# Two attention stages of a vision tower on one core: head pairs in layer 1, wide score matmuls in layer 2, and a causal mask added on VectorE

## The chip, the cores and the metric

The kernel runs on one core of a Trainium2 chip. The metric is the time of one execution on the device in microseconds (us). Engines are named as the profile names them: PE is TensorE (PEld its weight loads), DVE is VectorE, ACT is ScalarE, POOL is GpSimd, and SP is SyncE, which here only issues DMAs.

## The reference

The reference is a whole image tower: patch embedding, four layers of attention and feed-forward, batch 32, 64 tokens an image, width 256, 16 heads of 16 channels. Two of its parts matter here. Layer 1 is a differential attention: each head has two score maps with a causal mask, and the second is subtracted with a learned weight.

```
s1 = jnp.einsum('bhqd,bhkd->bhqk', q1, k1) * scale
s2 = jnp.einsum('bhqd,bhkd->bhqk', q2, k2) * scale
s1 = jnp.where(causal, neg, s1)
s2 = jnp.where(causal, neg, s2)
a1 = jax.nn.softmax(s1, axis=-1)
a2 = jax.nn.softmax(s2, axis=-1)
...
attn = a1 - lam.astype(dtype)[None, :, None, None] * a2
out = jnp.einsum('bhqk,bhkd->bhqd', attn, v)
```

Layer 2 is a linear attention. Over 64 tokens its prefix sums are the same as scores without softmax, with everything after the query's own position set to zero, times the values, divided by the row sum.

```
q_phi = jax.nn.elu(q) + 1.0
k_phi = jax.nn.elu(k) + 1.0
kv = k_phi[..., :, None] * v[..., None, :]
kv_prefix = jnp.cumsum(kv, axis=1)
k_prefix = jnp.cumsum(k_phi, axis=1)
num = jnp.einsum('bthd,bthdm->bthm', q_phi, kv_prefix)
denom = jnp.sum(q_phi * k_prefix, axis=-1, keepdims=True)
attn = num / (denom + 1e-06)
```

## The kernel before

The 2048 tokens are 16 tiles of 128, so a tile holds two images (`b` is 0 or 1 in the code). Each stage of a layer is a block in which every engine has its own list of instructions, written out by hand, and the engines meet only through counting semaphores (`wait_ge`, `then_inc`). The order within an engine is the order of the code.

`attend` serves layer 0 and layer 1. In layer 1 a unit is half the heads of a tile: 8 heads with two maps each, 16 maps of 64 by 64 for either image; there are 32 units. In one unit

- POOL (`mask_keys`, L410) writes `km`, the keys four times over, each copy with only one head's channels left;
- PE fills the score bank `pS`: in layer 1 two bfloat16 matmuls against an identity put the causal mask there (L438), and `scores` (L446) adds 16 float32 matmuls on top;
- DVE (`centre`) takes the row maximum (L489) and subtracts it into `probs` (L493), in layer 0 after adding the positional term in the bank (L487);
- ACT takes the exponential (L524); PE transposes it in 8 matmuls (`turn`, L455); ACT copies that to `pt` (L529);
- PE multiplies with the values (`context`, L467): 32 matmuls, one for a map and an image, each on 64 rows and 64 columns of the array, 17 moving columns (16 channels and a one for the row sum);
- DVE (`take`) takes the reciprocal of the row sums (L500) and scales (L502), and POOL (`finish`, L1668 to L1672) combines the two maps and, in every second unit, adds a bias into `h` (L1670).

The lists run ahead of each other: PE does `scores(u+1)`, `turn(u)`, `context(u-1)`; DVE does `centre(u+1)`, `take(u-1)`; POOL does `mask_keys(u+2)`, `finish(u-1)`. There are two buffers of everything.

`linear_mix_attend` does the same for layer 2 in 16 tiles. POOL writes `km` in two instructions (L2251); `scores` (L2271) has 16 matmuls with the masked keys as weights (128 columns) and 64 moving query columns; DVE multiplies the bank by the 0/1 triangle `seen` into `at` (L2303); `context` (L2286) has 16 matmuls of 128 rows, each for a pair of heads at once. For that, SP moves the values into `vb` by DMA (L2241): keys of one head in the upper 64 partitions, of its partner in the lower, with zeros elsewhere that POOL writes once (L2255). DVE then divides (L2311 to L2315). A tensor `a2_x` has the name `a_x` in the profile, and constants begin with `all_`.

A float32 matmul is two MATMUL records in the trace, with a weight load each; a transpose is one.

Of the kernel before, what the change touches and what calls it, by code (L numbers as in the profile page):

```python
# [22 lines left out]
ALU = mybir.AluOpType  # L23
ACT = mybir.ActivationFunctionType
AX = mybir.AxisListType.X

P = 128
# [92 lines left out]
def bc(ap, shape):  # L120
    return ap.broadcast_to(shape)
# [1363 lines left out]
QCH = 4  # L1485


def diff_attention_project(nc, D, K, h, qk, v):


# [133 lines left out]
def diff_attention(nc, D, K, h):  # L1624

    units = 2 * TILES
    with Stage(nc, "a1") as S:
# [30 lines left out]
        with Stage(nc, "a1h") as H:  # L1658
            qk, v = H.sb("qk", [P, 2 * QCH, TOKENS]), H.sb("v", [P, TILES, HEADS, WITH_SUM])
            diff_attention_project(nc, D, K, h, qk, v)  # L1660
            with Stage(nc, "a1m") as M:
                signed = M.sem("signed")

                def finish(pool, u, cx):

                    t, side = u // 2, u % 2
                    maps = cx.rearrange("p (a j) d -> p a j d", j=2)
                    pool.tensor_tensor(maps[:, :, 1], maps[:, :, 1], bc(sign[:, 8 * side:8 * side + 8].unsqueeze(2), [P, 8, HD]), ALU.mult).then_inc(signed, 1)  # L1668
                    if side:
# [4 lines left out]
                attend(nc, K, M, units, None, 0, lambda u: qk[:, u % 2 * 2:u % 2 * 2 + 2, u // 2 * P:u // 2 * P + P],  # L1674
                       lambda u: qk[:, QCH + u % 2 * 2:QCH + u % 2 * 2 + 2, u // 2 * P:u // 2 * P + P], lambda u, a: v[:, u // 2, u % 2 * 8 + a // 2],
                       K["causal_bf16"][:], None, finish, None)
# [535 lines left out]
def linear_mix_attend(nc, D, K, phi, v, ctx):  # L2212

    ring = 3
    with Stage(nc, "a2") as S:  # L2220
        seen = S.sb("seen", [P, SEQ])
        km = S.sb("km", [P, 2, KC, 2, 4, SEQ])
        at = S.sb("at", [P, 2, 2, KC, 2, 2, SEQ])
        vb = S.sb("vb", [P, ring, 2, 2, 8, HD + 1])
        den = S.sb("den", [P, 2, HEADS])
        pS = [S.ps(f"pS{s}", [P, 2, KC, 2, 2, SEQ]) for s in TWO]
        pC = [S.ps(f"pC{s}", [P, HEADS, HD + 1]) for s in TWO]
        v_in = [S.sem(f"v_in{n}") for n in range(ring)]
        loaded, cleared, km_ready, scored, at_ready, ctx_made, shifted, inverted, ctx_taken = (
            S.sem(n) for n in ("loaded", "cleared", "km_ready", "scored", "at_ready", "ctx_made", "shifted", "inverted", "ctx_taken"))  # L2230
        with nc.Block() as block:
            @block.sync
            def _(sp):
                sp.dma_start(seen[:], D["seen"]).then_inc(loaded, 16)
                sp.wait_ge(cleared, 1)
                for t in range(TILES):
                    if t >= ring:
                        sp.wait_ge(ctx_made, t - ring + 1)
                    for b in TWO:
                        for j in TWO:  # L2240
                            sp.dma_start(vb[64 * j:64 * j + 64, t % ring, b, j], v[64 * b:64 * b + 64, t, 8 * j:8 * j + 8]).then_inc(v_in[t % ring], 16)  # L2241

            @block.gpsimd
            def _(pool):
                def mask_keys(t):

                    if t >= 2:
                        pool.wait_ge(scored, t - 1)
                    for c in range(KC):
                        keys = phi[:, 2 + c, t * P:(t + 1) * P].rearrange("p (b k) -> p b k", b=2)  # L2250
                        pool.tensor_tensor(km[:, t % 2, c], bc(keys.unsqueeze(2), [P, 2, 4, SEQ]), bc(K["own_four_1"][:].unsqueeze(1).unsqueeze(3), [P, 2, 4, SEQ]),  # L2251
                                           ALU.mult).then_inc(km_ready, 1)

                mask_keys(0)
                pool.memset(vb[:], 0.0).then_inc(cleared, 1)  # L2255
                for t in range(1, TILES):
                    mask_keys(t)

            @block.tensor
            def _(pe):  # L2260
                def scores(t):
                    s = t % 2
                    pe.wait_ge(km_ready, 2 * t + 2)
                    if t >= 2:
                        pe.wait_ge(at_ready, t - 1)
                    for c in range(KC):
                        for l in TWO:
                            for b in TWO:
                                for r in TWO:
                                    rows = slice(64 * r, 64 * r + 64)  # L2270
                                    mm = pe.matmul(pS[s][:, r, c, l, b], km[rows, s, c, b, 2 * l:2 * l + 2].rearrange("p j k -> p (j k)"),  # L2271
                                                   phi[rows, c, t * P + 64 * b:t * P + 64 * b + 64], start=True, stop=True, skip_group_check=True)
                    mm.then_inc(scored, 1)

                def context(t):
                    s = t % 2
                    pe.wait_ge(at_ready, t + 1)
                    pe.wait_ge(v_in[t % ring], (t // ring + 1) * 64)
                    if t >= 2:
                        pe.wait_ge(ctx_taken, t - 1)  # L2280
                    for r in TWO:
                        for c in range(KC):
                            for l in TWO:
                                pair = 4 * c + 2 * r + l
# [12 lines left out]
            def _(dve):  # L2297
                def under_diagonal(t):
                    s = t % 2
                    dve.wait_ge(scored, t + 1)  # L2300
                    if t >= 2:
                        dve.wait_ge(ctx_made, t - 1)
                    dve.tensor_tensor(at[:, s].rearrange("p r c l b q -> p (r c l b) q"), pS[s].rearrange("p r c l b q -> p (r c l b) q"),  # L2303
                                      bc(seen[:].unsqueeze(1), [P, HEADS, SEQ]), ALU.mult).then_inc(at_ready, 1)
# [1020 lines left out]
def rows_of(w):  # L3325

    k, n = w.shape
    return w.reshape(k // P, P, n).transpose(1, 0, 2)
# [23 lines left out]
def host_layout(a):  # L3352
# [46 lines left out]
    halves = np.arange(DIM).reshape(8, 2, HD).transpose(1, 0, 2).reshape(DIM)  # L3399
    d["a2_wv"] = rows_of(wv[halves].T)  # L3400
# [36 lines left out]
```

## Time and profile before

| what | us |
|---|---|
| three timed executions | 2689.38, 2696.82, 2697.5 (median 2696.82) |
| profiled execution, its time | 2688.31 |
| profiled execution, its span | 2686.5 |
| layer 1's attention stage, from the first POOL mask to the last POOL add | 715.6 to 871.9 |
| layer 2's attention stage, from the first POOL mask to the last DVE scaling | 1187.9 to 1278.1 |

The span goes from the first to the last instruction of the core; the execution's own time holds another 1.8 us around it. The stages lie one behind the other, so what is won in a stage shows in the whole time. In a row of instructions the last number but one is the time that the engine was busy, the last the mean of one in ns; an "idle" entry names what ended the engine's wait.

### The profile page before, as it was taken

What the parts mean: (1) busy time and instruction counts of PE and PEld (TensorE: products, weight loads), DVE (VectorE), ACT (ScalarE), POOL (GpSimd) and SP (SyncE); (2) the same over time, 40 slices, a digit from 0 to 9 for tenths busy, and PEclk for the clock granted to TensorE, in tenths of its full rate; (3) what the DMA queues carried; (4) which work ended last, traced back from release to release, by engine and by line L of the source; (5) the groups of instructions that cost most, each with busy time, mean ns of one, the idle gap of its engine ahead of it and who ended that gap; (6) DMA issues with size and microseconds to landing.
All of it is one profiled execution on the core that took longest, in us unless ns stands there. A gap on an engine that the chain in (4) does not pass through costs nothing. (4 is left out here: it accounts for less than half of the span.)

```text
span 2686.5 us, 43346 instructions
## 1 busy us (share of the span) xinstructions
PE 2108.2 (78%) x16112; PEld 1710.6 (64%) x16112; DVE 1267.6 (47%) x2467; ACT 760.8 (28%) x1523; POOL 685.2 (26%) x573
## 2 busy tenths in 40 slices
PE   6869899959899336689659999954899977773877
PEld 5548778844587224559539999942788866532565
DVE  2238525546666795453433434342111125456637
ACT  0323445410144101140434444420222223112212
POOL 0014160050265111043121212004312236006821
PEclk9989899989999668885659999965899988886979
DMA  4386432230000000001010000021322111000000
GB/s 139 92 258 188 164 140 69 64 106 1 1 3 3 6 0 14 10 11 24 5 63 17 30 17 0 0 84 66 131 86 101 66 67 47 32 2 0 0 12 32
DMA packets 75218, 144.63 MB, mean 54 GB/s; under 512 B 12861, under 2 KB 51402, under 8 KB 71114
## 3 DMA queue, kind: packets, MB, share of 16 engines
q1 hardware_dynamic: 63690, 120.72, 14.0%
q0 software_dynamic: 6144, 16.79, 1.9%
q10 hardware_dynamic: 5248, 5.24, 0.6%
q8 instruction: 94, 1.54, 0.2%
q14 instruction: 42, 0.34, 0.0%
HBM read 92.51 MB, written 47.97 MB: 52 GB/s over the span
## 5 line engine op out<-in xcount | busy, mean ns | idle before, releaser
L700 DVE TENSOR_TENSOR a2m_hid_lo<-a2m_act_out,a2m_hid_hi 128x512 fp32r<-128x512 f32 x128 | 88.3, 751 | 175.3 <-ACT a2m_hid_hi L688 175.3
L575 PE MATMUL a2m_pY<-a2m_w_hi,a2m_hid_hi 128*128 128x256 f32 x512 | 145.2, 284 | 0.5
L576 PE MATMUL a2m_pY<-a2m_w_lo,a2m_hid_hi 128*128 128x256 f32 x512 | 144.9, 283 | 0.0
L577 PE MATMUL a2m_pY<-a2m_w_hi,a2m_hid_lo 128*128 128x256 f32 x512 | 144.9, 283 | 0.0
L683 ACT ACTIVATE a2m_act_out<-a2m_pH,a2m_b_now 128x512 f32<-128x512 f32 x128 | 87.0, 689 | 200.0 <-PE a2m_pH L577 195.3
L2604 PE MATMUL se_pY<-se_w,se_hid 128*128 128x256 f32 x640 | 138.8, 379 | 0.0
L2627 DVE COPY se_yr<-se_pY 128x256 f32<-128x256 f32 x40 | 17.0, 425 | 244.4 <-PE se_pY L2604 244.4
L2604 PEld LDWEIGHTS se_pY<-se_w,se_hid 128*128 128x128 f32 x640 | 121.4, 190 | 16.3
L575 PE MATMUL a2m_pH<-a2m_x_hi,a2m_w_hi 128*128 128x512 f32 x256 | 100.9, 394 | 15.8 <-POOL a2m_w_lo L634 15.8
L632 POOL TENSOR_TENSOR a2m_w_hi<-a2m_w,all_one 128x2048 fp32r<-128x2048 f32 x8 | 28.8, 3600 | 291.6 <-PE a2m_pY L577 223.6
L576 PE MATMUL a2m_pH<-a2m_x_lo,a2m_w_hi 128*128 128x512 f32 x256 | 100.6, 393 | 0.0
L575 PEld LDWEIGHTS a2m_pY<-a2m_w_hi,a2m_hid_hi 128*128 128x128 f32 x512 | 98.2, 192 | 3.6 <-issue 2.9
L577 PE MATMUL a2m_pH<-a2m_x_hi,a2m_w_lo 128*128 128x512 f32 x256 | 100.3, 392 | 0.0
L576 PEld LDWEIGHTS a2m_pY<-a2m_w_lo,a2m_hid_hi 128*128 128x128 f32 x512 | 98.2, 192 | 0.7
L577 PEld LDWEIGHTS a2m_pY<-a2m_w_hi,a2m_hid_lo 128*128 128x128 f32 x512 | 98.2, 192 | 0.0
L2640 ACT ACTIVATE se_hid<-se_pH,se_b_now 128x320 f32<-128x320 f32 x128 | 67.6, 528 | 78.0 <-PE se_pH L577 78.0
L410 POOL TENSOR_TENSOR a1m_km<-a1h_qk,all_own_four 128x1024 f32<-128x1024 f32 x32 | 60.4, 1893 | 112.2 <-POOLq L1515 112.2
L575 PE MATMUL se_pH<-se_x_hi,se_w_hi 128*128 128x320 f32 x256 | 83.2, 325 | 4.7 <-POOL se_w_lo L2572 4.7
L714 DVE SCALAR_TENSOR_TENSOR all_h<-a2m_pY,b_cw,all_h 128x256 f32<-128x256 f32 x128 | 58.0, 481 | 53.4 <-PE a2m_pY L577 53.0
L576 PE MATMUL se_pH<-se_x_lo,se_w_hi 128*128 128x320 f32 x256 | 82.4, 322 | 0.0
L577 PE MATMUL se_pH<-se_x_hi,se_w_lo 128*128 128x320 f32 x256 | 82.1, 321 | 0.0
L843 PE MATMUL te_pH<-te_xt,te_w_now 128*128 128x128 f32 x624 | 77.2, 277 | 0.4 <-ACT te_xt L937 0.4
(643 smaller groups left out, 5498.8 us busy)
## 6 DMA issues: line engine op xcount, KB each, us to landing
a_rel_dram<-a0p_rel SPq DMA_DIRECT2D x128, 128.0 KB, 2.4
se_w<-in_f_w SPq DMA_DIRECT2D x16, 1024.0 KB, 6.4
a0m_base<-a_rel_dram SPq DMA_DIRECT2D x64, 128.0 KB, 3.4
a0m_rel<-a_rel_dram SPq DMA_DIRECT2D x16, 512.0 KB, 4.6
f0w_w<-in_f_w SPq DMA_DIRECT2D x2, 4096.0 KB, 17.8
a2m_w<-in_a_w SPq DMA_DIRECT2D x8, 1024.0 KB, 4.8
tok_xt<-in_tok_x SPq DMA_DIRECT2D x16, 384.0 KB, 3.1
f_x_slots<-f2n_zero SPq DMA_DIRECT2D x8, 640.0 KB, 7.3
```

The lines of the kernel that those rows point to most:

```text
L410: pool.tensor_tensor(km[:, u % 2], bc(keys(u).unsqueeze(2), [P, 2, 4, P]), bc(K["own_four"][:].unsqueeze(1).unsqueeze(3), [P, 2, 4, P]), A ...
L575: pe.matmul(out, a[0], b[0], start=n == 0, stop=False)
L576: pe.matmul(out, a[0], b[1], start=False, stop=False)
L577: mm = pe.matmul(out, a[1], b[0], start=False, stop=n == last)
L632: pool.tensor_tensor(w_hi[:, s], w[:, s], bc(K["one"][:], [P, WIDTH]), ALU.mult).then_inc(hi_ready[s], 1)
L683: act.activation(act_out[:, n], pH[n][:], func, bias=b1_now[:, s, n:n + 1]).then_inc(pre_taken[n], 1)
L700: dve.tensor_tensor(hid_lo[:, g % 2, n], act_out[:, n], hid_hi[:, g % 2, n].bitcast(F32), ALU.subtract).then_inc(low_made[n], 1)
L714: dve.scalar_tensor_tensor(acc[:, tile], pY[t][:], cw[:, bass.ts(e * TILES + tile, 1)], acc[:, tile], ALU.mult, ALU.add).then_inc(y_taken[ ...
L843: mm = pe.matmul(pH[s][:, f], w1_now[:, s, c, f * P:(f + 1) * P], xt[:, s, c], start=c == 0, stop=c == KC - 1)
L2604: mm = pe.matmul(pY[r % 2][:], hid[:, s, f, n * P:(n + 1) * P], w2[:, s, f], start=f == 0, stop=f == FC - 1)
L2627: dve.tensor_copy(yr[:, s, n], pY[r % 2][:]).then_inc(y_taken[r % 2], 1)
L2640: act.activation(hid[:, s, f, g * HALF:(g + 1) * HALF], pH[k % 4][:], ACT.Silu, bias=b1_now[:, s, f:f + 1]).then_inc(pre_taken[k % 4], 1)
```

## The change

Layer 1 leaves `attend` for a function of its own, `attend_pairs`; layer 0 stays with `attend`. In `attend_pairs` the score bank lies query by key (not two maps side by side), so that one score matmul has four heads and 256 moving columns and a transposed block holds a pair of maps. The mask matmuls are gone; DVE adds `causal` in the score bank before it takes the maximum. The context multiplies a pair of maps at once, 128 rows by 64 columns, against values that SP lays out in `vb` with zeros.

Layer 2 goes the other way in its context: it uses one matmul for a head and an image, and takes `v` where it is, so `vb`, its DMAs and its zeros are gone there. Its scores mask the queries and not the keys: the weights are 64 key columns, and the moving side has 256 columns.

```diff
+def attend_pairs(nc, K, S, units, queries, keys, values, of_base, finish):
...
+    vb = S.sb("vb", [P, ring, 2, 2, 8, WITH_SUM])
...
+            def load_values(u):
+                if u >= ring:
+                    sp.wait_ge(context_made, u - ring + 1)
+                for b in TWO:
+                    for j in TWO:
+                        sp.dma_start(vb[64 * j:64 * j + 64, u % ring, b, j], values(u, j)[64 * b:64 * b + 64]).then_inc(v_in[u % ring], 16)
...
+            mask_keys(0)
+            pool.memset(vb[:], 0.0).then_inc(cleared, 1)
+            mask_keys(1)
+            for u in range(units):
+                if u + 2 < units:
+                    mask_keys(u + 2)
+                if u:
+                    pool.wait_ge(context_taken, u)
+                    finish(pool, u - 1, cx[:, (u - 1) % 2]).then_inc(finished, 1)
...
+                for c in TWO:
+                    for b in TWO:
+                        images = slice(64 * b, 64 * b + 64)
+                        for r in TWO:
+                            rows = slice(64 * r, 64 * r + 64)
+                            heads = slice(8 * r + 4 * c, 8 * r + 4 * c + 4)
+                            mm = pe.matmul(pS[s][images, heads], queries(u)[rows, c, images], km[rows, s, c, :, images],
+                                           start=True, stop=True, skip_group_check=True)
...
+                for g in range(8):
+                    for b in TWO:
+                        images = slice(64 * b, 64 * b + 64)
+                        mm = pe.matmul(pC[s][images, 2 * g:2 * g + 2], pt[:, s, g, images], vb[:, u % ring, b, :, g],
+                                       start=True, stop=True, skip_group_check=True)
...
+                dve.tensor_tensor(pS[s][:], pS[s][:], bc(of_base.unsqueeze(1), [P, HEADS, SEQ]), ALU.add).then_inc(based, 1)
+                dve.wait_ge(based, u + 1)
+                dve.tensor_reduce(mx[:, s], pS[s][:], AX, ALU.max).then_inc(max_ready, 1)
...
-                attend(nc, K, M, units, None, 0, lambda u: qk[:, u % 2 * 2:u % 2 * 2 + 2, u // 2 * P:u // 2 * P + P],
...
+                attend_pairs(nc, K, M, units, lambda u: qk[:, u % 2 * 2:u % 2 * 2 + 2, u // 2 * P:u // 2 * P + P],
...
+                    pool.tensor_tensor(qm[:, t % 2], bc(phi[:, 0:2, t * P:(t + 1) * P].unsqueeze(2), [P, KC, 4, P]),
+                                       bc(K["own_four_1"][:].unsqueeze(1).unsqueeze(3), [P, KC, 4, P]), ALU.mult).then_inc(qm_ready, 1)
...
-                                    mm = pe.matmul(pS[s][:, r, c, l, b], km[rows, s, c, b, 2 * l:2 * l + 2].rearrange("p j k -> p (j k)"),
-                                                   phi[rows, c, t * P + 64 * b:t * P + 64 * b + 64], start=True, stop=True, skip_group_check=True)
+                                mm = pe.matmul(pS[s][images, r, c], phi[rows, 2 + c, t * P + 64 * b:t * P + 64 * b + 64], qm[rows, s, c, :, images],
+                                               start=True, stop=True, skip_group_check=True)
...
-                                    mm = pe.matmul(pC[s][64 * b:64 * b + 64, 2 * pair:2 * pair + 2], at[:, s, r, c, l, b], vb[:, t % ring, b, :, pair],
-                                                   start=True, stop=True, skip_group_check=True)
+                                    mm = pe.matmul(pC[s][images, head], at[images, s, r, c, n], v[images, t, head], start=True, stop=True, skip_group_check=True)
```

In the rows below, a line holds what an engine runs in order: the source line, the operation, what is written and read, the shape of the result, and how many there are. First PE in the first units of layer 1's stage, before (`a1m_pS0` and `a1m_pS1` are the two score banks, `a1m_pC0` a context bank, `all_causal_bf16` the mask):

```order
L455 MATMUL a1m_pT<-all_ident,a1m_probs 128x128 x8
L438 MATMUL a1m_pS0<-all_causal_bf16,all_ident_bf16 128x512 x2
L446 MATMUL a1m_pS0<-a1m_km,a1h_qk 64x2x64 x16
L455 MATMUL a1m_pT<-all_ident,a1m_probs 128x128 x8
L467 MATMUL a1m_pC0<-a1h_v,a1m_pt 64x17 x32
```

and now, at the same place:

```order
L1568 MATMUL a1m_pT<-all_ident,a1m_probs 128x128 x8
L1559 MATMUL a1m_pS0<-a1m_km,a1h_qk 64x256 x8
L1568 MATMUL a1m_pT<-all_ident,a1m_probs 128x128 x8
L1580 MATMUL a1m_pC0<-a1m_vb,a1m_pt 64x34 x16
L1559 MATMUL a1m_pS1<-a1m_km,a1h_qk 64x256 x8
```

The two mask matmuls of a unit are gone, its scores and its context have half as many matmuls with twice the columns, and the order of the blocks is the same.

Next DVE in the third unit of that stage, before and now:

```order
L489 TENSOR_REDUCE a1m_mx<-a1m_pS0 128x16
L493 TENSOR_TENSOR a1m_probs<-a1m_pS0,a1m_mx 128x1024
L500 RECIPROCAL a1m_rinv<-a1m_pC0 128x16
L502 TENSOR_TENSOR a1m_cx<-a1m_pC0,a1m_rinv 128x256
L489 TENSOR_REDUCE a1m_mx<-a1m_pS1 128x16
```

```order
L1599 TENSOR_TENSOR a1m_pS0<-a1m_pS0,all_causal 128x1024
L1601 TENSOR_REDUCE a1m_mx<-a1m_pS0 128x16
L1605 TENSOR_TENSOR a1m_probs<-a1m_pS0,a1m_mx 128x1024
L1612 RECIPROCAL a1m_rinv<-a1m_pC0 128x16
L1614 TENSOR_TENSOR a1m_cx<-a1m_pC0,a1m_rinv 128x256
```

One addition over 1024 elements stands ahead of each unit's maximum; nothing else moved on DVE.

Last PE at the start of layer 2's attention stage (`a2_pS`, `a2_pC` are its score and context banks), before and now:

```order
L2271 MATMUL a2_pS0<-b2b_phi,a2_km 128x64 x16
L2271 MATMUL a2_pS1<-b2b_phi,a2_km 128x64 x16
L2286 MATMUL a2_pC0<-a2_vb,a2_at 64x34 x16
L2271 MATMUL a2_pS0<-b2b_phi,a2_km 128x64 x16
L2286 MATMUL a2_pC1<-a2_vb,a2_at 64x34 x16
```

```order
L2402 MATMUL a2_pS0<-a2_qm,b2b_phi 64x256 x8
L2402 MATMUL a2_pS1<-a2_qm,b2b_phi 64x256 x8
L2417 MATMUL a2_pC0<-b2b_v,a2_at 64x17 x32
L2402 MATMUL a2_pS0<-a2_qm,b2b_phi 64x256 x8
L2417 MATMUL a2_pC1<-b2b_v,a2_at 64x17 x32
```

The scores have half as many matmuls with four times the moving columns, the context twice as many with half the columns, and the order of the blocks is the same.

## Rows read from the trace of the kernel before

**Rows 1.** The page: busy time of each engine, its share of the span, instructions.

```profile
PE 2108.2 (78%) x16112; PEld 1710.6 (64%) x16112; DVE 1267.6 (47%) x2467; ACT 760.8 (28%) x1523; POOL 685.2 (26%) x573
```

**Rows 2.** Engine busy time by stretch: layer 0, layer 1, layer 2.

```profile
core 0: us, PE busy (x) PEld busy (x) DVE busy (x) ACT busy (x) POOL busy (x), PEclk, DMA share, GB/s
215.00:260.00 45.00, 45.00 (x991) 39.98 (x989) 40.75 (x54) 18.63 (x26) 22.52 (x19) 1.00 0.69 207
740.00:860.00 120.00, 120.00 (x2792) 99.25 (x2791) 82.54 (x106) 56.54 (x80) 78.37 (x91) 1.00 0.01 3
1187.90:1278.20 90.30, 87.19 (x1024) 84.32 (x1024) 33.25 (x64) 0.00 (x0) 33.92 (x33) 0.50 0.11 27
```

**Rows 3.** Timeline of one unit of layer 1: start us, busy us, engine, line.

```profile
783.37 0.60 PE L438 MATMUL a1m_pS<-all_causal_bf,all_ident_bf 128*128 128x512 bf16 x2
...
783.77 0.42 DVE L502 TENSOR_TENSOR a1m_cx<-a1m_pC,a1m_rinv 128x256 f32<-128x256 f32 x1
...
783.90 1.10 PE L446 MATMUL a1m_pS<-a1m_km,a1h_qk 64*64 64x128 f32 x32
784.28 0.40 POOL L1668 TENSOR_TENSOR a1m_cx<-a1m_cx,a_sign 128x128 f32<-128x128 f32 x1 [1.21 <-DVE a1m_cx L502]
...
784.93 1.09 PE L455 MATMUL a1m_pT<-all_ident,a1m_probs 128*128 128x128 f32 x8
785.07 1.23 DVE L489 TENSOR_REDUCE a1m_mx<-a1m_pS 128x16 f32<-128x1024 f32 x1 [0.88 <-PE a1m_pS L446]
...
785.96 2.04 PE L467 MATMUL a1m_pC<-a1h_v,a1m_pt 64*64 64x17 f32 x64
786.07 1.08 ACT L529 ACTIVATE a1m_pt<-a1m_pT 128x512 f32<-128x512 f32 x2 [1.92 <-PE a1m_pT L455]
...
787.93 0.61 PE L438 MATMUL a1m_pS<-all_causal_bf,all_ident_bf 128*128 128x512 bf16 x2
```

**Rows 4.** Timeline of layer 0's attention, where 256 columns move in its projection, PE.

```profile
109.90 2.08 PE L355 MATMUL a0p_pR<-a0p_emb,a_qk 64*32 64x256 f32 x64
```

**Rows 5.** Timeline of one tile of layer 0's attention: DVE and ACT.

```profile
228.55 1.23 DVE L487 TENSOR_TENSOR a0m_pS<-a0m_pS,a0m_base 128x1024 f32<-128x1024 f32 x1 [0.32 <-PE a0m_pS L446]
...
229.82 1.22 DVE L489 TENSOR_REDUCE a0m_mx<-a0m_pS 128x16 f32<-128x1024 f32 x1
...
231.15 1.23 DVE L493 TENSOR_TENSOR a0m_probs<-a0m_pS,a0m_mx 128x1024 f32<-128x1024 f32 x1
...
232.29 0.25 DVE L500 RECIPROCAL a0m_rinv<-a0m_pC 128x16 f32<-128x16 f32 x1
232.41 1.06 ACT L524 ACTIVATE a0m_probs<-a0m_probs 128x1024 f32<-128x1024 f32 x1 [1.78 <-DVE a0m_probs L493]
...
232.57 0.42 DVE L502 TENSOR_TENSOR a0m_cx<-a0m_pC,a0m_rinv 128x256 f32<-128x256 f32 x1
...
232.91 0.42 DVE L555 BATCH_NORM_STATS2 all_stats<-all_h 128x6 f32<-128x256 f32 x1
```

**Rows 6.** Timeline of POOL in a unit of layer 1 with the bias addition.

```profile
779.71 0.40 POOL L1668 TENSOR_TENSOR a1m_cx<-a1m_cx,a_sign 128x128 f32<-128x128 f32 x1 [1.78 <-DVE a1m_cx L502]
...
781.17 1.89 POOL L410 TENSOR_TENSOR a1m_km<-a1h_qk,all_own_four 128x1024 f32<-128x1024 f32 x1
```

**Rows 7.** Timeline of the last contexts of layer 1, PE's weight loads.

```profile
862.89 6.59 PEld L467 LDWEIGHTS a1m_pC<-a1h_v,a1m_pt 64*64 64x64 f32 x128 [0.17 <-issue]
```

**Rows 8.** Timeline of layer 2's attention: its start, and one tile.

```profile
1189.86 1.46 POOL L2255 MEMSET a_vb<- 128x1632 f32 x1
1189.97 6.90 PEld L2271 LDWEIGHTS a_pS<-b2b_phi,a_km 64*128 64x128 f32 x64 [7.93 <-POOL a_km L2251]
...
1202.46 1.79 PEld L2286 LDWEIGHTS a_pC<-a_vb,a_at 128*64 128x64 f32 x32
...
1202.58 1.23 DVE L2303 TENSOR_TENSOR a_at<-a_pS,a_seen 128x1024 f32<-128x1024 f32 x1 [2.69 <-PE a_pS L2271]
...
1204.32 3.49 PEld L2271 LDWEIGHTS a_pS<-b2b_phi,a_km 64*128 64x128 f32 x32
```

More of the change, by code:

```diff
@@ L1672, in finish @@
                     return pool.tensor_tensor(ctx[:, t, side * P:(side + 1) * P].rearrange("p (a d) -> p a d", d=HD), maps[:, :, 0], maps[:, :, 1], ALU.add)
-                attend(nc, K, M, units, None, 0, lambda u: qk[:, u % 2 * 2:u % 2 * 2 + 2, u // 2 * P:u // 2 * P + P],
-                       lambda u: qk[:, QCH + u % 2 * 2:QCH + u % 2 * 2 + 2, u // 2 * P:u // 2 * P + P], lambda u, a: v[:, u // 2, u % 2 * 8 + a // 2],
-                       K["causal_bf16"][:], None, finish, None)
+                attend_pairs(nc, K, M, units, lambda u: qk[:, u % 2 * 2:u % 2 * 2 + 2, u // 2 * P:u // 2 * P + P],
+                             lambda u: qk[:, QCH + u % 2 * 2:QCH + u % 2 * 2 + 2, u // 2 * P:u // 2 * P + P],
+                             lambda u, j: v[:, u // 2, u % 2 * 8:u % 2 * 8 + 8], K["causal"][:, 0], finish)
         with Stage(nc, "a1n") as N:
@@ L2212, in linear_mix_attend @@
 def linear_mix_attend(nc, D, K, phi, v, ctx):
-    ring = 3
     with Stage(nc, "a2") as S:
         seen = S.sb("seen", [P, SEQ])
-        km = S.sb("km", [P, 2, KC, 2, 4, SEQ])
-        at = S.sb("at", [P, 2, 2, KC, 2, 2, SEQ])
-        vb = S.sb("vb", [P, ring, 2, 2, 8, HD + 1])
+        qm = S.sb("qm", [P, 2, KC, 4, P])
+        at = S.sb("at", [P, 2, 2, KC, 4, SEQ])
         den = S.sb("den", [P, 2, HEADS])
-        pS = [S.ps(f"pS{s}", [P, 2, KC, 2, 2, SEQ]) for s in TWO]
+        pS = [S.ps(f"pS{s}", [P, 2, KC, 4, SEQ]) for s in TWO]
         pC = [S.ps(f"pC{s}", [P, HEADS, HD + 1]) for s in TWO]
-        v_in = [S.sem(f"v_in{n}") for n in range(ring)]
-        loaded, cleared, km_ready, scored, at_ready, ctx_made, shifted, inverted, ctx_taken = (
-            S.sem(n) for n in ("loaded", "cleared", "km_ready", "scored", "at_ready", "ctx_made", "shifted", "inverted", "ctx_taken"))
+        loaded, qm_ready, scored, at_ready, ctx_made, shifted, inverted, ctx_taken = (
+            S.sem(n) for n in ("loaded", "qm_ready", "scored", "at_ready", "ctx_made", "shifted", "inverted", "ctx_taken"))
         with nc.Block() as block:
@@ L2234, in _ @@
                 sp.dma_start(seen[:], D["seen"]).then_inc(loaded, 16)
[L2235 to L2241, printed above, removed]
             @block.gpsimd
             def _(pool):
-                def mask_keys(t):
+                for t in range(TILES):
                     if t >= 2:
                         pool.wait_ge(scored, t - 1)
[L2249 to L2257, printed above, removed]
+                    pool.tensor_tensor(qm[:, t % 2], bc(phi[:, 0:2, t * P:(t + 1) * P].unsqueeze(2), [P, KC, 4, P]),
+                                       bc(K["own_four_1"][:].unsqueeze(1).unsqueeze(3), [P, KC, 4, P]), ALU.mult).then_inc(qm_ready, 1)
             @block.tensor
@@ L2262, in scores @@
                     s = t % 2
-                    pe.wait_ge(km_ready, 2 * t + 2)
+                    pe.wait_ge(qm_ready, t + 1)
                     if t >= 2:
@@ L2266, in scores @@
                     for c in range(KC):
[L2267 to L2270, printed above, removed]
-                                    mm = pe.matmul(pS[s][:, r, c, l, b], km[rows, s, c, b, 2 * l:2 * l + 2].rearrange("p j k -> p (j k)"),
-                                                   phi[rows, c, t * P + 64 * b:t * P + 64 * b + 64], start=True, stop=True, skip_group_check=True)
+                        for b in TWO:
+                            images = slice(64 * b, 64 * b + 64)
+                            for r in TWO:
+                                rows = slice(64 * r, 64 * r + 64)
+                                mm = pe.matmul(pS[s][images, r, c], phi[rows, 2 + c, t * P + 64 * b:t * P + 64 * b + 64], qm[rows, s, c, :, images],
+                                               start=True, stop=True, skip_group_check=True)
                     mm.then_inc(scored, 1)
@@ L2282, in context @@
                         for c in range(KC):
-                            for l in TWO:
-                                pair = 4 * c + 2 * r + l
+                            for n in range(4):
+                                head = 8 * c + 4 * r + n
                                 for b in TWO:
-                                    mm = pe.matmul(pC[s][64 * b:64 * b + 64, 2 * pair:2 * pair + 2], at[:, s, r, c, l, b], vb[:, t % ring, b, :, pair],
-                                                   start=True, stop=True, skip_group_check=True)
+                                    images = slice(64 * b, 64 * b + 64)
+                                    mm = pe.matmul(pC[s][images, head], at[images, s, r, c, n], v[images, t, head], start=True, stop=True, skip_group_check=True)
                     mm.then_inc(ctx_made, 1)
@@ L2302, in under_diagonal @@
                         dve.wait_ge(ctx_made, t - 1)
-                    dve.tensor_tensor(at[:, s].rearrange("p r c l b q -> p (r c l b) q"), pS[s].rearrange("p r c l b q -> p (r c l b) q"),
+                    dve.tensor_tensor(at[:, s].rearrange("p r c n q -> p (r c n) q"), pS[s].rearrange("p r c n q -> p (r c n) q"),
                                       bc(seen[:].unsqueeze(1), [P, HEADS, SEQ]), ALU.mult).then_inc(at_ready, 1)
@@ L3398, in host_layout @@
     wq, wk, wv = a["L2_attn_w_qkv"].reshape(3, DIM, DIM)
-    halves = np.arange(DIM).reshape(8, 2, HD).transpose(1, 0, 2).reshape(DIM)
-    d["a2_wv"] = rows_of(wv[halves].T)
+    d["a2_wv"] = rows_of(wv.T)
     d["a2_wqk"] = np.concatenate([rows_of(wq.T), rows_of(wk.T)], 2).reshape(P, KC, 4, P)
```

94 lines of the change are left out of this document (93 added, 1 removed).

## The prediction

> **What bounds the kernel now.** I read the page first: PE is busy for 78% of the span [rows 1], but that is a mean over stages that follow one another, so it prices nothing here. The table of stretches does [rows 2]. In the middle of layer 1's attention PE is busy for 120.0 of 120 us and DVE for 82.5; in layer 2's attention PE is busy for 87.2 of 90.3 us and DVE for 33.3. PE sets the pace in both stages, and the reader should note one difference in the last columns: the granted clock is 1.00 (2.4 GHz) in layer 1 and 0.50 (1.2 GHz) in layer 2.
>
> The timeline of one unit of layer 1 shows what PE's time is made of [rows 3]: the mask matmuls start at 783.37, the scores at 783.90, the transposes at 784.93, the context at 785.96, and the next mask at 787.93. That is 0.53 + 1.03 + 1.03 + 1.97 = 4.56 us a unit, and 32 units are the stage. In layer 2 the same reading of one tile [rows 8] gives 1.86 us from the context's first load (1202.46) to the scores' first (1204.32), and the 32 score loads take 3.49 us, one pair (two row halves, at once) each 0.218 us. The context's 32 loads take 1.79 us, a pair 0.112. A tile is 5.46 us, 16 tiles 87.4. DVE waits 2.69 us for PE's scores there. The low clock was there from the stage's first matmul: its 64 loads take 6.90 us, the same 0.216 a pair.
>
> **The change in layer 1.** PE loses the 0.53 us of mask matmuls. The scores keep their time: half as many matmuls, 256 columns for 128. That 256 columns go through at the same price a column is seen in layer 0's projection, where 64 records on eight tiles of the array take 2.08 us from the first start to the last end [rows 4], some 0.22 us for eight at once; four groups of ours are 0.87, against 0.86 now. The context has 32 weight loads of 64 columns for 64, and a load sets its pace (a pair of records takes 0.06 us on 17 columns in layer 1, and in layer 2, on 34 columns at half the clock, 0.112), so 1.97 becomes 1.0. PE then needs 1.03 + 1.03 + 1.0 = 3.06 us a unit.
>
> So PE is no longer the bound, and what is next is DVE. Layer 0 runs the new DVE list already, with an addition of the same size in the bank [rows 5]: from its start to the reduction 1.27 us, from there to the subtraction 1.33, to the reciprocal 1.14, to the scaling 0.28, and on 0.34; the first three make 3.74 us. All are 4.36 us a unit without any wait. The mask is broadcast over the heads, where layer 0's term is not; layer 2's product with the broadcast triangle takes the same 1.23 us [rows 8], so I add nothing.
>
> The lists then have a loop that today hides behind PE. POOL's mask for unit u+3 stands behind `finish(u-1)`, which waits for DVE's scaling. From the scaling's start (783.77) to POOL's (784.28) is 0.51 us [rows 3]; in every second unit POOL needs 1.46 us with the bias addition (779.71 to 781.17) and then 1.89 for the mask [rows 6]; from PE's first score to DVE is 1.17 (783.90 to 785.07). Together 5.03 us. DVE, meanwhile, reaches the same place after 0.34 + 3.74 + 0.28 + 0.34 = 4.70. So in every second unit DVE waits 0.33 us; the shorter `finish` of the other units (0.89, 784.28 to 785.17 where the next mask starts) gives 4.46 and no wait. Mean: 4.36 + 0.17 = 4.53 us. The loop through ACT (exponential to transposes 1.1, transposes 1.03, context 1.0, scores 1.17, then 1.27 + 1.33 + 1.23 on DVE, 8.1 us for two units) is shorter. Against 4.57, 32 units win 32 x 0.04 = 1.3 us: 1.5 us of PE are taken out of each unit and almost nothing comes back.
>
> At the ends: the first exponential comes 1.27 us later, for the addition. POOL clears `vb` between the first two masks, 1.46 us [rows 8]; DVE is busy with unit 0 for 3.8 us then, which hides it, but PE stands thinly used, and I allow 2 us for a lower clock at the start. The last two contexts, which took 6.59 us [rows 7], halve; the last then waits for its own copies (1.08, rows 3's ACT line), so I count 2 us won. The 128 value DMAs stay hidden: the same four a tile in layer 2 left PE busy for 87.2 of 90.3 us [rows 2]. Layer 1: -1.3 + 1.3 + 2 - 2 = 0 us, bounds from -6 (no POOL wait) to +2 with the clock as it is.
>
> **The change in layer 2.** The scores move 16 records of 256 columns on four quarters of the array: at 2.4 GHz 0.86, at 1.2 twice that, 1.71 us, for 3.41 (16 pairs of 0.2134) now. The context has 64 records for 32, and a pair keeps its price, since the load is 64 columns as before: layer 1's last contexts, which have this very form, run 128 loads in 6.59 us without a seam between units [rows 7], 0.103 a pair, part of it at the high clock; at 1.2 GHz 0.107. So 32 x 0.107 = 3.41 for 1.71. The two swaps cancel: 5.12 before, 5.12 after. What differs is the rest, 5.46 - 5.12 = 0.34 us a tile, the gaps where PE goes from scores to context and back. Before, the array changes there between 64 by 128 and 128 by 64; now both are 64 by 64. Bounds: the gaps go (5.12) or stay (5.46). I take 5.2, nearer the first, since at the seam of two contexts in one form [rows 7] there is no gap: 16 x 0.26 = 4.2 us won. POOL's mask of 1.89 us a tile and DVE's 2.1 (33.25 over 16 tiles, rows 2) hide behind 5.2.
>
> The Trainium skill (TensorEngine Tiling (Array Packing), Tiling Modes, Key Properties) says that a change of the tiling mode drains TensorE, a change of tile in one mode not; the trace's gaps agree, 0.34 us for two changes, and by the rule alone the gain would be 5.4. The same page (Performance Considerations, Instruction Overhead) speaks against this half: it says that a matmul on few columns costs as much as one on 60, and advises against splitting what is already small, as the context here does from 34 columns to 17. The row agrees (0.107 for either), so by that rule the context costs 27 us more, which the scores just pay.
>
> **Sum.** 0 - 4.2 = -4 us. The profiled execution took 2688.3, 8.5 below the median of the timed ones; the four lie from 2688.3 to 2697.5, mean 2693.0. I set the change against that mean: 2689 us.
>
> **Rivals.**
>
> *Layer 1 loses the clock* (slower). PE's share falls from 120/120 to 3.06/4.53, 68%. At 1.2 GHz its 3.06 us become 6.1, and a unit costs 1.6 us more than 4.53. This decides from 8 units on (8 x 1.6 = 12.8, less 4.2, is over 0.3%); a third of the stage gives 2689 + 16 = 2705, all of it 2740. For it: layer 2's PE, never idle, was left at 0.50, so busy records alone don't hold the level. Against it: layer 0's attention, where PE also stands behind DVE (the addition waits only 0.32 us for it) [rows 2, 5], holds 1.00. The Trainium skill (TensorE: Matmul & The Clock Gate, Part 1) says that the low clock is the default and activity lifts it; this trace agrees with its two levels. Chance 18%.
>
> *Layer 2 gets the high clock.* Its scores now fill all four quarters, twice 1.7 us in a row at the start. At 2.4 GHz a tile is 2.9 us, the stage 40 us shorter: 2649; held for a few us only, 2685. Against: two thirds of a tile are still context, and 90 us of PE without a pause did not raise it before [rows 2]. Chance 8%.
>
> *POOL is not in DVE's way.* If masks run early enough, the unit is 4.36, 5.4 us more: 2683. Against: the order of the list. Chance 12%.
>
> *Layer 2 stays as it is.* The gaps are waits on semaphores and not drains; 5.46 a tile, 2693. Chance 12%.
>
> **How the numbers follow.** The forecast has 50%. What a measurement can tell from no change is 0.3%, 8 us. Faster by more: the second rival, two thirds of the third, and a fifth of the forecast for the spread of the base, 0.26. Slower: most of the first rival and little else, 0.15. Within: 0.59. The range takes in a part of the clock rivals on both sides, 2676 (the third rival, and the low base) to 2705 (a third of layer 1 at 1.2 GHz). The likeliest case alone is 2683 to 2696.
>
> **What would show it.** In layer 1: the DVE addition near 1.23 us, units of 4.4 and 4.7 us in turn, DVE's wait of 0.3 us for scores in every second one with PE's scores waiting for POOL's `km`, PE busy for about 68%, granted clock 1.00. In layer 2: the context at 3.4 us a tile, scores at 1.7, no gap over 0.1 us between them, granted clock 0.50. A granted clock of 0.50 in the middle of layer 1, or 1.00 in layer 2, would make the prediction wrong by more than all its other terms.

## The result, and the profile after

The changed kernel took 2655.41 us (median of four executions, 2652.53 to 2656.32), the kernel before, measured alongside, 2694.32: a ratio of 0.9855, 95% interval 0.9836 to 0.9875, some 39 us faster. The forecast was 2689 with a range up from 2676, and it missed. What came is the second rival, layer 2 at the high clock (2649 there). Twelve further executions, told below as an experiment, add that this holds for only a part of the executions.

Here is the table of stretches of the changed kernel, columns as in [rows 2]: layer 0, the middle of layer 1's attention, and layer 2's attention, which is now 49.2 us long.

```profile
core 0: us, PE busy (x) PEld busy (x) DVE busy (x) ACT busy (x) POOL busy (x), PEclk, DMA share, GB/s
215.00:260.00 45.00, 45.00 (x1002) 40.16 (x1004) 41.03 (x54) 19.02 (x27) 22.53 (x18) 1.00 0.70 213
740.00:860.00 120.00, 88.30 (x1426) 66.78 (x1422) 107.56 (x129) 54.41 (x77) 76.58 (x88) 0.94 0.13 31
1193.40:1242.60 49.20, 46.53 (x1280) 42.55 (x1280) 33.02 (x64) 0.00 (x0) 30.17 (x16) 0.92 0.02 4
```

In layer 1 the bound has passed from PE (120.0 of 120 us before) to DVE (107.6 of 120). In layer 2 PE is still the bound, with half the time: the granted clock is 0.92 over the stretch, and was 0.50 [rows 2]. The stage, from POOL's first product to DVE's last division, went from 90.2 to 49.4 us. Where it turns is seen in the stretches of its start:

```profile
1195.30:1198.70 3.40, 3.38 (x32) 1.59 (x32) 1.23 (x1) 0.00 (x0) 3.10 (x2) 0.50 0.00 0
1198.70:1206.00 7.30, 7.30 (x217) 6.96 (x210) 5.28 (x9) 0.00 (x0) 5.43 (x4) 0.95 0.02 4
1206.00:1240.00 34.00, 34.00 (x1010) 32.25 (x1006) 25.53 (x52) 0.00 (x0) 19.74 (x11) 1.00 0.02 4
```

The timeline of PE over the same start, which answers to [rows 8]:

```profile
1195.32 3.83 PE L2402 MATMUL a_pS<-a_qm,b2b_phi 64*64 64x256 f32 x32 [6.96 <-POOL a_qm L2387]
1198.93 2.17 PE L2417 MATMUL a_pC<-b2b_v,a_at 64*64 64x17 f32 x61
...
1201.90 1.93 PE L2417 MATMUL a_pC<-b2b_v,a_at 64*64 64x17 f32 x61
...
1204.63 1.58 PE L2417 MATMUL a_pC<-b2b_v,a_at 64*64 64x17 f32 x49
```

The first two score blocks (32 records) run at the low level, and from the first context on PE runs at the high one. The context of one tile starts at 1201.90, that of the next at 1204.63: 2.73 us a tile, where it was 5.46. There is no gap where scores and context meet.

In layer 1 the timeline of DVE, PE and POOL answers to [rows 3, 6]:

```profile
780.44 1.23 DVE L1599 TENSOR_TENSOR a1m_pS<-a1m_pS,all_causal 128x1024 f32<-128x1024 f32 x1 [0.38 <-PE a1m_pS L1559]
...
783.08 1.09 PE L1559 MATMUL a1m_pS<-a1m_km,a1h_qk 64*64 64x256 f32 x16 [0.35 <-POOL a1m_km L1531]
...
784.80 1.22 DVE L1599 TENSOR_TENSOR a1m_pS<-a1m_pS,all_causal 128x1024 f32<-128x1024 f32 x1
...
786.43 1.89 POOL L1531 TENSOR_TENSOR a1m_km<-a1h_qk,all_own_four 128x1024 f32<-128x1024 f32 x1
...
788.46 1.09 PE L1559 MATMUL a1m_pS<-a1m_km,a1h_qk 64*64 64x256 f32 x16 [0.91 <-POOL a1m_km L1531]
...
789.61 1.23 DVE L1599 TENSOR_TENSOR a1m_pS<-a1m_pS,all_causal 128x1024 f32<-128x1024 f32 x1 [0.38 <-PE a1m_pS L1559]
```

The additions start 4.36 and 4.81 us apart: one unit at DVE's own pace, one in which DVE waits for scores that waited for POOL's masked keys. Over the stage, the view of the score bank counts those waits (us, times):

```profile
L1599 DVE TENSOR_TENSOR a1m_pS<-a1m_pS,all_causal x32: 1222/1228/1233, 720.2 to 864.8; 128x1024 f32<-128x1024 f32 x32
...
  POOL a1m_km L1531: 25.4, 28
...
  DVE a1m_pS L1599: 12.6, 16
```

DVE's 32 additions span 144.6 us, 4.66 a unit, and wait in 16 units. The end of the stage is 3.0 us later against its start than before. So layer 1 gave back 3 us and layer 2 won 41; the other stages moved by a few us either way.

### The profile page after: what moved, and what is told of

Read it like the earlier page. It is cut to its first block and busy times, and to the rows that moved or that the text cites. A ratio compares the mean times of both kernels' runs of the same rounds, so it can differ in the third digit from the quotient of the medians.

```text
span 2653.4 us, 40753 instructions
## 1 busy us (share of the span) xinstructions
PE 2030.7 (77%) x14768; PEld 1629.8 (61%) x14768; DVE 1303.8 (49%) x2499; ACT 761.0 (29%) x1523; POOL 683.4 (26%) x557
```

## The experiments

Ratios are to runs of the kernel before on the same chip. Where a time is set beside the changed kernel's, that is the 2655 us above, from another measurement; the median of the kernel before lay between 2690.64 and 2694.32 us in all four measurements. Theory C is that the whole gain is layer 2's stage at the high clock.

**The change of layer 2 alone.** The kernel before, with `linear_mix_attend` and the host's `a2_wv` of the changed one:

```
 def linear_mix_attend(nc, D, K, phi, v, ctx):      # as in the change
-    d["a2_wv"] = rows_of(wv[halves].T)
+    d["a2_wv"] = rows_of(wv.T)
```

> The kernel before with the change of layer 2 alone. Theory C (the whole gain of the change is layer 2's stage at the high clock): layer 2's stage takes 49 us in place of 90.2, granted clock 0.9 there, layer 1 as before; the whole is 41 to 43 us faster than before, that is 2 to 3 us faster than the changed kernel. Rival L (layer 1's new form bears part of the gain, by what it leaves behind for later stages): less than 36 us.

Measured: 2653.93 us against 2690.64, ratio 0.9863 (0.9849 to 0.9877), 37 us faster; layer 2's stage 49.4 us again, 41 less than before, as theory C had it. The whole is 4 us short of theory C's 41 to 43, and its interval (33 to 41 us) reaches below rival L's 36, so this time alone does not decide between the two; the next experiment does.

**The change of layer 1 alone.** The kernel before, with `attend_pairs`:

```
-                attend(nc, K, M, units, None, 0, ...
+                attend_pairs(nc, K, M, units, ...
```

> The kernel before with the paired attention of layer 1 alone. Theory C: layer 1's stage 159 us in place of 156, layer 2's 90 us at a clock of 0.50, the whole 1 to 5 us slower than before. The prediction's sum for this part, 0 us: within 2 us of before. Rival L: over 4 us faster.

Measured: 2693.5 against 2690.64, ratio 1.0007 (0.9998 to 1.0015): no change that can be told, and none of the gain, so rival L is out. The stretches of layer 1's middle and of layer 2, and the additions:

```profile
740.00:860.00 120.00, 84.33 (x1456) 64.26 (x1456) 110.15 (x131) 55.69 (x78) 79.24 (x92) 1.00 0.13 32
...
1190.00:1288.00 98.00, 87.19 (x1024) 84.32 (x1024) 33.23 (x64) 5.13 (x3) 35.33 (x36) 0.51 0.10 25
```
```profile
L1599 DVE TENSOR_TENSOR a1m_pS<-a1m_pS,all_causal x32: 1222/1232/1233, 719.3 to 861.3; 128x1024 f32<-128x1024 f32 x32
```

In this execution layer 1's clock held 1.00 in the middle; the additions span 142.0 us, 4.58 a unit, and the stage ends 1.2 us later against its start than before. Layer 2 is at 0.50, as before.

**Two score blocks further apart.** In the changed kernel POOL clears an unused tile ahead of the second tile's masked queries:

```
+                    if t == 1:
+                        pool.memset(pause[:], 0.0)          # [P, 4096]
                     pool.tensor_tensor(qm[:, t % 2], ...
```

> The changed kernel, with a memset of 128x4096 on POOL ahead of the second tile's masked queries in layer 2, so that the second block of scores comes some 5 us after the first in place of 0.7 us; all of the work is done. Theory C, with the start of the stage deciding (two blocks of scores that follow one another raise the clock, and what comes after holds it): the clock stays at 0.50 in the whole stage, 5.12 us a tile, the stage 87 to 92 us, the whole 36 to 43 us slower than the changed kernel. Rival S (the steady loop raises the clock by itself, wherever it starts): the clock rises within a few tiles, the whole 4 to 12 us slower. Rival F (the new form needs no high clock for its gain): 4 us slower, the stage 53 us with a clock of 0.50.

Measured: 2687.85 against 2690.64, ratio 0.9994 (0.9985 to 1.0003), all ten executions at 2685 or above; that is 32 us slower than the changed kernel, for 36 to 43 expected. PE's timeline and the stretch of the stage:

```profile
1190.83 1.99 PE L2405 MATMUL a_pS<-a_qm,b2b_phi 64*64 64x256 f32 x16 [6.96 <-POOL a_qm L2390]
...
1196.13 1.99 PE L2405 MATMUL a_pS<-a_qm,b2b_phi 64*64 64x256 f32 x16 [3.31 <-POOL a_qm L2390]
...
1197.89 3.43 PE L2420 MATMUL a_pC<-b2b_v,a_at 64*64 64x17 f32 x61
```
```profile
1188.90:1277.90 89.00, 82.40 (x1280) 75.36 (x1280) 33.23 (x64) 0.12 (x1) 33.62 (x17) 0.50 0.01 2
```

The reader should see the pause of 3.31 us between the first two blocks, and that the clock stays at 0.50 for all 16 tiles, with PE busy for 82.4 of 89 us. The new form alone, at the low clock, is worth 4.9 us (88.6 less the pause's 3.3, against 90.2). Rivals F and S are out: of the 41 us that the stage won, 5 are the form and the rest is the clock, and the steady loop didn't raise it.

**The old form, warmed.** The kernel before, with dense matmuls where PE waits for POOL; the scores overwrite what they leave:

```
+                for n in range(16):
+                    pe.matmul(pS[1][:, 0], K["ident_bf16"][:], K["causal_bf16"][:], start=True, stop=True, ...)
                 scores(0)
```

> The kernel before, with 16 dense bfloat16 matmuls of 512 columns put ahead of layer 2's first scores, while TensorE waits for POOL anyway; all of the work is done, and their result is overwritten. Theory C, in its strong form (the old form would hold the high clock too, once it has it): 16 tiles at 2.9 us (half of 5.12, and the gaps of 0.34), the stage 50 to 56 us, the whole 34 to 40 us faster than before. Theory C, in its weak form (the new form is what holds the clock): the clock is high for some tiles and falls back, 0 to 20 us faster. Rival F: 1 to 4 us slower, for the dense matmuls.

Measured: 2656.72 against 2690.64, ratio 0.9866 (0.9848 to 0.9885), 34 us faster with not one line of the change in it. The stretch of steady tiles, and PE from one context to the next:

```profile
1200.00:1240.00 40.00, 39.87 (x841) 38.43 (x842) 25.25 (x50) 0.00 (x0) 27.09 (x28) 1.00 0.21 50
```
```profile
1215.86 1.13 PE L2286 MATMUL a_pC<-a_vb,a_at 128*64 128x34 f32 x32
1216.91 2.00 PE L2271 MATMUL a_pS<-b2b_phi,a_km 64*128 64x64 f32 x32
1218.84 1.13 PE L2286 MATMUL a_pC<-a_vb,a_at 128*64 128x34 f32 x32
```

The old form holds 1.00 once it has it, at 2.98 us a tile; the stage takes 54.1 us. So the strong form of theory C holds: what the change brought is a start that can raise the clock.

**Layer 1's POOL loop.** The changed kernel with three buffers of masked keys, filled three units ahead:

```
-    km = S.sb("km", [P, 2, 2, 4, P])   # wait_ge(scored, u - 1), mask_keys(u + 2)
+    km = S.sb("km", [P, 3, 2, 4, P])   # wait_ge(scored, u - 2), mask_keys(u + 3)
```

> The changed kernel with three buffers for layer 1's masked keys in place of two, and POOL masking them three units ahead, so that no finish stands between a unit's context and the keys that its scores need next. Theory P (POOL's loop is what keeps layer 1 from DVE's pace of 4.36 us a unit, as the prediction had it): DVE's add no longer waits for the scores, 4.40 us a unit in place of 4.62, the whole 5 to 8 us faster than the changed kernel. Rival D (the stretches at the low clock are what costs): the unit stays at 4.55 to 4.62 us, the whole within 2 us of the changed kernel.

Measured: 2649.17 against 2693.96, ratio 0.9833 (0.9818 to 0.9849), against 0.9855 (0.9836 to 0.9875) without the edit; the intervals overlap, and the trace decides. Its score bank, over the stage:

```profile
L1600 DVE TENSOR_TENSOR a1m_pS<-a1m_pS,all_causal x32: 1220/1222/1232, 722.1 to 857.4; 128x1024 f32<-128x1024 f32 x32
...
  DVE a1m_pS L1600: 5.8, 2
```

DVE waits in 2 units in place of 16, and the additions span 135.3 us, 4.36 a unit, DVE's own pace. The stage is 151.2 us long, 8 less than in the changed kernel. The clock is 1.00 in the middle of this stage, but so it was with layer 1 alone, at 4.58 a unit with two buffers; so the pace comes from the third buffer. Theory P holds.

**PE kept busy in layer 1.** The changed kernel, with the mask's two bfloat16 matmuls put back ahead of the scores, which overwrite them:

```
+                for r in TWO:
+                    pe.matmul(pS[s][:, 8 * r:8 * r + 8], K["ident_bf16"][:], K["causal_bf16"][:], start=True, stop=True, ...)
                 pe.wait_ge(km_ready, u + 1)
```

> The changed kernel, with the two bfloat16 matmuls of the mask put ahead of each unit's scores as before, and overwritten by the scores, VectorE's add kept: PE busy 3.6 us of a unit in place of 3.06, DVE's work unchanged. Theory D (the stretches at the low clock cost layer 1 its time): the clock is 1.00 through the stage, unit 4.4 to 4.5, the whole 3 to 6 us faster than the changed kernel, for more work. Theory P: the clock is 1.00, but the unit stays at 4.55 to 4.65, the whole within 2 us.

Measured: five executions at 2650.22 to 2654.08, one, the profiled one, at 2689.17; the kernel before 2693.96. Layer 1's middle in that one:

```profile
740.00:860.00 120.00, 98.49 (x1524) 65.44 (x1524) 110.91 (x133) 56.56 (x79) 79.38 (x93) 1.00 0.14 32
```

The clock is 1.00 (0.94 in the changed kernel), for more work on PE; a unit is 4.54 us in place of 4.66 (the additions span 140.8 us). So of the 0.3 us a unit by which the changed kernel misses DVE's pace, about 0.1 is stretches at the low clock, and the rest the POOL loop (one trace of each kernel; layer 1 alone, at a clock of 1.00, gives 4.58). Both theories had a part. The execution at 2689 spoke to another point: its layer 2 stayed at 0.50.

**The mask by matmuls, with the paired context.** The addition is taken out of DVE's list, and the mask put in by PE:

```
+                for r in TWO:
+                    pe.matmul(pS[s][:, 8 * r:8 * r + 8], K["ident_bf16"][:], of_base, start=True, stop=False, ...)
...
-                                           start=True, stop=True, skip_group_check=True)
+                                           start=False, stop=True, skip_group_check=True)
...
-                dve.tensor_tensor(pS[s][:], pS[s][:], bc(of_base.unsqueeze(1), [P, HEADS, SEQ]), ALU.add).then_inc(based, 1)
```

> The changed kernel with the causal mask put into layer 1's score bank by two bfloat16 matmuls a unit again, and VectorE's add taken out (3.06 + 0.53 us a unit on PE, 4.36 less 1.23 on DVE). Theory P: the paired context is a gain and the add is what it was spent on; the unit takes 3.6 (PE) to 3.9 us (POOL's loop), the clock is 1.00 through layer 1, the whole 22 to 32 us faster than the changed kernel. Rival W (the wait for POOL's masked keys or for ACT takes the place of the add): unit 4.3 or more, less than 12 us faster.

And the same with the three buffers of masked keys:

> The two edits to layer 1 together: mask by matmuls, and three buffers of masked keys. Theory P: PE is the bound with 3.6 us a unit, the whole 30 to 34 us faster than the changed kernel. If POOL's loop was no bound: as the mask by matmuls alone, within 2 us.

Measured, the first: 2629.35 and 2629.64, and 2662.98 and 2665.89. The second: 2621.80 and 2622.42, and 2656.26 and 2662.55. Two groups each, some 35 us apart, so the medians (2646.31, 2639.34) mean little. In layer 1 a unit takes 3.88 us (reductions 120.2 us from first to last) and 3.72 (115.3), for 4.50 before (139.5) and 4.66 in the changed kernel. The reductions before, and with both edits:

```profile
L489 DVE TENSOR_REDUCE a1m_mx<-a1m_pS x32: 1217/1225/1226, 718.7 to 858.2; 128x16 f32<-128x1024 f32 x32
```
```profile
L1602 DVE TENSOR_REDUCE a1m_mx<-a1m_pS x32: 1216/1224/1226, 720.5 to 835.8; 128x16 f32<-128x1024 f32 x32
```

 Against the changed kernel's executions at 2655 the faster groups win 26 and 33 us, as theory P had it. The slower group is the same layer 2 as in the run ahead: in the profiled 2662.98 its first context goes at the low clock's pace after the very same start, a wait of 6.96 us and 3.83 us for two blocks:

```profile
1168.77 3.83 PE L2402 MATMUL a_pS<-a_qm,b2b_phi 64*64 64x256 f32 x32 [6.96 <-POOL a_qm L2387]
1172.38 3.43 PE L2417 MATMUL a_pC<-b2b_v,a_at 64*64 64x17 f32 x61
```

**The changed kernel again**, with no edit, for twelve more executions.

> The changed kernel, unedited, for more executions. Theory V: the same start can miss the high clock, so that about one execution in five is at 2684 to 2692 us, the others at 2652 to 2657. Rival N (only the variants with matmuls of the mask in layer 1 miss it): all at 2652 to 2657.

Measured: seven executions at 2652.57 to 2655.97, five at 2684.16 to 2689.67, the kernel before 2691.12. The median ratio of 0.9908 (0.9874 to 0.9942) lies between two groups. Theory V holds, with more misses than one in five. The profiled execution is one at 2688.79:

```profile
1194.03 3.84 PE L2402 MATMUL a_pS<-a_qm,b2b_phi 64*64 64x256 f32 x32 [6.96 <-POOL a_qm L2387]
1197.64 3.43 PE L2417 MATMUL a_pC<-b2b_v,a_at 64*64 64x17 f32 x61
...
1202.76 3.43 PE L2417 MATMUL a_pC<-b2b_v,a_at 64*64 64x17 f32 x61
```
```profile
1192.10:1277.80 85.70, 82.27 (x1280) 75.30 (x1280) 33.21 (x64) 0.26 (x1) 30.19 (x16) 0.50 0.01 2
```

The same program, the same wait, the same two blocks; the reader should set 3.43 us for the first context beside the 2.17 above. A tile is 5.12 us (1197.64 to 1202.76), the stage 85.2 us.

**No gap between the two blocks.** The first scores wait for the masked queries of two tiles:

```
-                    pe.wait_ge(qm_ready, t + 1)
+                    pe.wait_ge(qm_ready, max(t + 1, 2))
```

> The changed kernel with TensorE's first scores of layer 2 held until POOL has masked the queries of two tiles, so that the second block of scores follows the first with no gap (0.69 us in the changed kernel), and the stage begins 1.9 us later. If the gap between the blocks is what makes some executions miss the high clock: none misses, all at 2652 to 2659 us. If the start's place in time is what decides: about one in five at 2684 or more, as before.

Measured: seven executions at 2651.41 to 2658.18, five at 2688.11 to 2691.1. In the profiled one, at 2651.41, the two blocks are one run of 3.34 us:

```profile
1194.50 3.34 PE L2402 MATMUL a_pS<-a_qm,b2b_phi 64*64 64x256 f32 x32 [8.81 <-POOL a_qm L2387]
```

As many executions miss as without the edit, so the gap of 0.69 us is not what decides.

**The changed kernel, warmed**, by 12 dense matmuls ahead of `scores(0)`, as in the old form above.

> The changed kernel with 12 dense bfloat16 matmuls of 512 columns ahead of layer 2's first scores, while TensorE waits for POOL's first masked queries. Theory V: no execution misses; the two first score blocks take 1.9 us less, the dense matmuls 1 to 3 us beyond the wait that covers them, so all executions at 2651 to 2659 us. Rival N: spread as without them.

Measured: 2655.41 (2653.29 to 2655.47, four executions), ratio 0.9863 (0.9849 to 0.9878). None misses; four executions alone would show little where 5 of 12 miss, but with the five of the next experiment it is nine of nine. The stage, 50.0 us, is no shorter: the first scores come 2.4 us later after POOL's start than without them, since the dense matmuls outlast the wait that they fill, and the two blocks take 1.96 us in place of 3.83.

```profile
1192.99 4.03 PE L2421 MATMUL a_pS<-all_causal_bf,all_ident_bf 128*128 128x512 bf16 x11 [5.41 <-PEq L2293]
1196.95 1.96 PE L2402 MATMUL a_pS<-a_qm,b2b_phi 64*64 64x256 f32 x32
```

**Everything together.** The mask by matmuls, three buffers, and the 12 dense matmuls.

> The paired attention with the mask by matmuls and three buffers of masked keys, and 12 dense bfloat16 matmuls of 512 columns ahead of layer 2's first scores. Theory V (the earlier variants fell into two groups, about 34 to 40 us apart, because layer 2's start raised the clock in 22 executions of the new form of layer 2 and not in 5): with the dense matmuls it is raised in every execution, all of them between 2614 and 2626 us. Rival N (the two groups come from elsewhere, or the dense matmuls don't make it sure): some above 2645 again.

Measured: 2622.54 us (2620.73 to 2624.22, five executions) against 2691.12, ratio 0.9744 (0.9732 to 0.9757), and none in a second group. It beats both kernels: 69 us under the kernel before, 33 under the changed one at its better. Its layer 1 and its layer 2:

```profile
740.00:820.00 80.00, 75.33 (x1217) 53.42 (x1230) 64.71 (x86) 45.65 (x64) 65.36 (x77) 1.00 0.16 40
...
1160.00:1216.00 56.00, 47.84 (x1291) 42.47 (x1292) 33.13 (x64) 4.90 (x2) 30.40 (x18) 0.93 0.01 4
```
```profile
1160.86 3.82 PE L2422 MATMUL a_pS<-all_causal_bf,all_ident_bf 128*128 128x512 bf16 x11 [5.41 <-PEq L2294]
1164.62 1.96 PE L2403 MATMUL a_pS<-a_qm,b2b_phi 64*64 64x256 f32 x32
1167.13 1.98 PE L2418 MATMUL a_pC<-b2b_v,a_at 64*64 64x17 f32 x61 [0.55 <-DVE a_at L2436]
```

PE is the bound of layer 1 again (75.3 of 80 us), with a unit of 3.72 us, and layer 2 is at the high clock from its first scores.

## Why the prediction was wrong

**The step that failed** is the clock of layer 2. The sum priced both halves of a tile at 1.2 GHz, "the low clock was there from the stage's first matmul", and gave the high clock 8% on two grounds: that two thirds of a tile are still context, and that 90 us of PE without a pause had not raised it before. Both speak of the steady loop. The runs show that the loop doesn't raise the clock in either form (the new one behind the pause, the old one in the kernel before), and keeps it in either form where it was raised (the new one in the changed kernel, the old one warmed). What counts is the start, and the rival named it itself, "twice 1.7 us in a row at the start", and left it at that. Its own numbers were near: 2.9 us a tile and 40 us won in the stage, against 2.73 and 41.

**The start is not sure.** The new form, with nothing added in layer 2, was in the faster group in 29 of 39 executions of six kernels (the changed one measured twice). The old form without dense matmuls was so in none of 71, all between 2685 and 2700 us. With dense matmuls ahead, all 13 were in the faster group, with the pause none of 10.

One thing goes with the group in the traces. While PE waits ahead of the stage, its granted clock falls from 1.00 to 0.50, and how far that lies ahead of the first scores differs from one execution to the next. In the five profiled executions of the new form that were raised it was 4.0, 2.8, 2.7, 2.4 and 2.1 us (no gap, where the scores wait longer; three buffers; the changed kernel; layer 2 alone; the mask by matmuls with three buffers). In the three that were not, leaving out the one with the pause, it was 2.0 us (the mask by matmuls; PE kept busy; the changed kernel again). Here are the same 0.40 us, from 2.6 to 2.2 us ahead of the first scores, in the changed kernel's two profiled executions, first the one that was raised, then the one that was not:

```profile
1192.72:1193.12 0.40, 0.00 (x0) 0.00 (x0) 0.00 (x0) 0.00 (x0) 0.32 (x1) 0.50 0.00 0
```
```profile
1191.43:1191.83 0.40, 0.00 (x0) 0.00 (x0) 0.00 (x0) 0.00 (x0) 0.32 (x1) 1.00 0.00 0
```

The Trainium skill (TensorE: Matmul & The Clock Gate, Part 1, What's actually happening) says that activity is watched in a window that runs free of the kernel, so that the point where the clock rises differs from run to run. The two groups and the eight distances agree with that; no run set the distance on purpose, and 2.1 and 2.0 us lie close together, so that it decides is argued, not shown.

The distance is not all: the old form was not raised with the fall 2.4 us ahead (the kernel before) and 2.9 us (layer 1 alone), nor the new form with it 2.7 us ahead and the pause between its blocks. Why two blocks of the new form can raise the clock, and two of the old form, 7.09 us without a gap, never did, is open: the new ones work on all four quarters of the array, which was not varied by itself.

```profile
1189.97 7.09 PE L2271 MATMUL a_pS<-b2b_phi,a_km 64*128 64x64 f32 x64 [7.10 <-POOL a_km L2251]
```

**The other terms of layer 2.** Where the clock stayed low, the forecast can be checked as it stood: 5.12 us a tile for its 5.2 (its lower bound), the stage 5 us shorter for its 4.2 (85.2 for 90.2), the whole at 2684 to 2690 for its 2689. The gaps of 0.34 us a tile went, where both halves use tiles of one shape; the shape was not varied by itself. The Trainium skill (TensorEngine Tiling (Array Packing), Tiling Modes, Key Properties) says that a change of the tiling mode drains TensorE. The trace agrees: a tile without the changes is 0.34 us shorter at the low clock, and 0.25 at the high one (2.98 to 2.73). The context of 64 records on 17 columns takes 0.107 us a pair, as counted.

**Layer 1** was seen rightly, and its sum mis-sized. PE's list (1.09 us of scores, 1.09 of transposes, 1.13 of context by their records) stands behind DVE's; the addition takes 1.23 us on the broadcast mask; the units go in turn at 4.36 and 4.81 us for 4.36 and 4.70; the POOL loop is the cause, since without it the unit is 4.36 and the stage 5 us shorter than before (bound: 6). What was mis-sized is the difference of the units. The sum set its 4.53 against 4.57, read from one unit; over the whole stage the kernel before takes 4.50 a unit (139.5 us from the first reduction to the last), so 4.53 was already a loss of 1 us and no gain of 1.3. Measured was 4.58 at a clock of 1.00, 2.5 us more over the stage (142.0), of which the ends gave back half: the part alone lost 1.2 us. In the changed kernel the stage lost 3.0 us, and 3.6 in the profiled execution of its repeat: the first rival in small, a clock of 0.94 and 0.97 in the middle, worth less than 0.1 us a unit (4.66 and 4.62 for 4.58). The forecast of 1.00 there did not hold, and its bound of +2 was too narrow by 1 to 2 us.

**"Layer 1 loses the clock"**, at 1.6 us a unit over many units, did not come; the stretches at the low clock were short. **"POOL is not in DVE's way"** and **"layer 2 stays as it is"** are out by the same rows.

## What to carry to other kernels

Where a stage runs at the low clock, ask what its first microseconds look like and not only what its loop does: the loop may hold a level that it can't reach, and a few dense matmuls in a wait at the start can then be worth more than a new form of the loop. Time a change that touches such a stage over many executions, since its gain may be there in some and not in others. And where a change relieves one engine by loading another, look for the half that pays by itself: here the paired context won only when the addition that came with it was undone.

## What was not expected of the hardware

The same program, with the same wait (6.96 us) and the same first 3.83 us of matmuls, went on at either level of TensorE's clock, and kept it for the stage: 49.4 or 85.2 us. The one difference found ahead of the scores is when the clock had fallen in the wait, 2.7 or 2.0 us before them. PE was busy for 40.0 of 40 us in the middle of the slower one at a granted clock of 0.50, so that a busy PE row says nothing of its level:

```profile
1200.00:1240.00 40.00, 40.00 (x628) 37.13 (x627) 16.48 (x32) 0.00 (x0) 14.31 (x8) 0.50 0.01 2
```
